# One ring of eight PSUM banks in place of two sets of four, and an earlier load of edge weights

**Profiler page.** One profiled execution on the slowest core, in us unless ns is written; L12 is line 12 of the kernel. 1 busy time (PEld: TensorE's weight loads), 2 busy tenths in 40 slices (PEclk: granted clock), 3 DMA queues, 4 the chain that ended last, 5 costly groups with the idle time before them and its releaser, 6 DMA issues.

```text
span 692.0 us, 12544 instructions
## 1 busy us (share of the span) xinstructions
PE 636.5 (92%) x4744; PEld 468.2 (68%) x4744; DVE 510.2 (74%) x1224; ACT 294.0 (42%) x538; POOL 83.6 (12%) x48
## 2 busy tenths in 40 slices
PE   4675999999989989999998998999999899999997
PEld 3432575778756776668756686586885578676886
DVE  6999877996479954799467984689747996558732
ACT  4144384354252642535415362254624364223720
POOL 2426002001120020200202002020022002000000
PEclk9888899999998999999999999999999999999999
DMA  8984960009940099302990059800796009500701
GB/s 318 230 326 92 333 123 1 1 1 197 262 182 1 1 222 291 129 1 31 235 346 29 1 103 201 337 1 1 151 238 251 1 1 229 107 1 0 183 2 62
DMA packets 146221, 90.38 MB, mean 131 GB/s; under 512 B 134768, under 2 KB 135408, under 8 KB 141168
## 3 DMA queue, kind: packets, MB, share of 16 engines
q1 hardware_dynamic: 146160, 89.54, 49.5%
HBM read 47.58 MB, written 8.39 MB: 81 GB/s over the span
## 4 chain that ended last, share of the span: by engine, by line
DVE 33%; PE 32%; SPq 11%; DMA 8%; issue 7%; ACT 7%; DVEq 0%; ACTq 0%
PE narrow L463 9%; SPq L241 8%; PE narrow L475 7%; PE wide L432 7%; DVE incidence L719 6%; DVE junk L728 5%; PE wide L416 4%; DMA edge_weights<-adj 4%; DMA z<-z_split_ring 3%; PE narrow L451 3%; DVE stat L704 3%; DVE z L785 2%; SPq L248 2%; DVE stat L789 2%; DVE h_split L710 2%
## 5 line engine op out<-in xcount | busy, mean ns | idle before, releaser
L463 PE MATMUL narrow<-xw_split,incidence 128*128 128x256 f16 x1024 | 118.4, 279 | 9.5 <-DVE edge_means L824 9.5
L463 PEld LDWEIGHTS narrow<-xw_split,incidence 128*128 128x128 bf16 x1024 | 101.9, 100 | 26.1 <-DVE edge_means L824 10.8
L416 PE MATMUL wide<-incidence_t,edge_means 128*128 128x512 bf16 x512 | 115.1, 386 | 3.9 <-DVE edge_means L862 3.9
L475 PE MATMUL narrow<-edge_means,incidence_t 128*128 128x256 f16 x1024 | 114.1, 273 | 1.5 <-DVE residual L843 1.5
L475 PEld LDWEIGHTS narrow<-edge_means,incidence_t 128*128 128x128 bf16 x1024 | 99.7, 98 | 16.1 <-DVE residual L843 3.1
L397 PE MATMUL narrow<-h_split,incidence 128*128 128x257 f16 x448 | 99.0, 273 | 4.7 <-DVE edge_means L862 4.6
L511 ACT ACTIVATE edge_means<-narrow,edge_inverse 128x256 f16<-128x256 f32 x124 | 57.4, 475 | 105.0 <-PE narrow L463 64.7
L728 DVE SCALAR_TENSOR_TENSOR junk<-incidence,edge_weights 128x1024 f32<-128x1024 bf16 x64 | 77.7, 1215 | 28.9 <-DMA edge_weights<-adj 28.9
L399 PE MATMUL narrow<-h_split,incidence 128*128 128x256 f16 x448 | 98.9, 273 | 0.0
L416 PEld LDWEIGHTS wide<-incidence_t,edge_means 128*128 128x128 f16 x512 | 50.6, 99 | 65.4 <-DVE edge_means L862 5.3
L451 PE MATMUL narrow<-w_split,z 128*128 128x256 f16 x768 | 87.7, 276 | 7.7 <-issue 6.7
(11 more groups left out here) (89 smaller groups left out, 640.2 us busy)
## 6 DMA issues: line engine op xcount, KB each, us to landing
adj_in<-adj SPq DMA_DIRECT2D x32, 1024.0 KB, 11.7
out<-residual SPq DMA_DIRECT2D x32, 256.0 KB, 2.8
x_in<-x SPq DMA_DIRECT2D x7, 1024.0 KB, 6.6
edge_weights<-adj SPq DMA_DIRECT2D x8, 512.0 KB, 4.9
x_in<-x SPq DMA_DIRECT2D x2, 512.0 KB, 4.6
z<-w2t SPq DMA_DIRECT2D x1, 512.0 KB, 5.6
z<-w1t SPq DMA_DIRECT2D x1, 512.0 KB, 8.3
incidence_t<-incidence SPq DMA_TRANSPOSE x32, 5.4
```

The lines of the kernel that those rows point to most:

```text
L416: last = nc.tensor.matmul(wide[j][:, :], edge[:, et, part, P * dt:P * (dt + 1)], inc_t[:, b.slot, 4 * half:4 * (half + 1), et, :], start=( ...
L463: last = nc.tensor.matmul(acc[:, 0:DOUT], inc[:, b.slot, ct, P * et:P * (et + 1)], xw[:, ct, part, :], start=(ct == 0 and part == HI), sto ...
L475: last = nc.tensor.matmul(acc[:, 0:DOUT], inc_t[:, b.slot, ct, et, :], edge[:, et, part, :], start=(et == 0 and part == HI), stop=(et == T ...
```

**Starting point.**

| what | before |
|---|---|
| time, median of 3 runs (lowest to highest) | 691.65 us (691.07 to 693.44) |
| the profiled execution: its span | 692.0 us |
| PE busy | 636.5 us, 92% of the span |
| DVE busy | 510.2 us, 74% |
| ACT busy | 294.0 us, 42% |
| mean granted TensorE clock | 0.973 of full speed |

**Task.**

```python
h = relu(layernorm(x))                                 # C=1024 nodes, 256 features
H = (adj != 0);  w = adj[:, 0, :]
Dn = 1 / (H @ w);  Be = 1 / H.sum(axis=nodes)
def conv(x, W, b):
    m = Be * (H.T @ (x @ W.T))                         # edge means
    return Dn * (H @ m) + b
h = layernorm(relu(conv(h, W1, b1))) * gamma + beta    # 512 features
out = conv(h, W2, b2) + x                              # 256 features
```

**Change tried.** All eight banks become one ring. A function `bank` gives each tile the bank of its place in PE's order of tiles (44 tiles for a batch), modulo 8, so a tile reuses the bank of the tile eight places before it. PE waits for that tile's drain, and the readers on ACT and DVE take the bank from the same function. On SyncE the load of the edge weights of batch b+2 moves from behind the transposes of b+2 to the head of the step. The loop over pairs of batches stays.

```diff
-        narrow = [... psum_tensor(f"narrow{i}", [P, BANK], F32) for i in range(4)]
-        wide = [... psum_tensor(f"wide{i}", [P, BANK], F32) for i in range(4)]
+        acc_ring = [... psum_tensor(f"acc{i}", [P, BANK], F32) for i in range(RING)]   # RING = 8
+        def bank(stage, b, i):
+            first = isinstance(b.loop, int) and b.offset == 0
+            opening = isinstance(b.loop, int) and b.offset < 2
+            last = isinstance(b.loop, int) and b.offset == N - 1
+            k = b.offset
+            if stage == "A":
+                at = (0, 2 * T + 4)[k] if opening else 8 * T + PER_BATCH * (k - 2)   # PER_BATCH = 44, T = 8
+            elif stage == "B":
+                at = T if first else 4 * T + 4 + PER_BATCH * (k - 1)
+            elif stage == "C":
+                at = T + 4 if first else 6 * T + PER_BATCH * (k - 1)
...
+            return acc_ring[(at + i) % RING]
@@ SyncE, step(b)
+                if turn_h:
+                    load_edge_weights(b.next(2))
                 for q in range(QUARTERS):
...
                 if turn_h:
                     for q in range(QUARTERS):
                         transpose_inc(b.next(2), q)
-                    load_edge_weights(b.next(2))
@@ PE, stage A
-                        acc = take_narrow(b, et, t1_ready, out_ready, b.next(-2))
+                        pe.wait_ge(out_ready, b.next(-2).count(T, et + 1))
@@ PE, stage B
-                        pe.wait_ge(c_drained, b.count(T, 5 + j - T))
+                        pe.wait_ge(xf_ready, b.next(-1).count(T, j + 1))
@@ PE, stage C
-                    if t >= 4:
-                        pe.wait_ge(c_drained, b.count(T, t - 3))
+                    if not (isinstance(b.loop, int) and b.offset == 0):
+                        pe.wait_ge(t2_ready, b.next(-1).count(T, t + 1))
@@ PE, stage D
-                        acc = take_narrow(b, t, xf_ready, t1_ready, b.next(1))
+                        pe.wait_ge(t1_ready, b.next(1).count(T, t + 1))
@@ PE, stage E
-                    acc = take_narrow(b, et, t2_ready, xf_ready, b)
+                    if final:
+                        pe.wait_ge(xf_ready, b.count(T, et + 1))
+                    elif et < 4:
+                        pe.wait_ge(xf_ready, b.count(T, et + 5))
+                    else:
+                        pe.wait_ge(pt_ready, b.next(1).count(4, et - 3))
@@ PE, stage F
-                    acc = take_narrow(b, ct, out_ready, t2_ready, b)
+                    if final:
+                        pe.wait_ge(t2_ready, b.count(T, ct + 1))
+                    else:
+                        pe.wait_ge(c_drained, b.next(1).count(T, ct + 1))
```

More of the change, by code:

```diff
@@ L92, in hypergraph_block @@
     ZRING = 6
+    RING = 8
+    BIAS_BANK = 7
+    PER_BATCH = 5 * T + 4
     with ExitStack() as ctx:
@@ L142, in hypergraph_block @@
         beta_cols = z[:, 6, :].rearrange("p (t m) -> p t m", m=P)
-        narrow = [ctx.enter_context(nc.psum_tensor(f"narrow{i}", [P, BANK], F32)) for i in range(4)]
-        wide = [ctx.enter_context(nc.psum_tensor(f"wide{i}", [P, BANK], F32)) for i in range(4)]
-        first_banks = wide + narrow
+        acc_ring = [ctx.enter_context(nc.psum_tensor(f"acc{i}", [P, BANK], F32)) for i in range(RING)]
+        def bank(stage, b, i):
[9 more added lines that the diff above has]
+                at = T + 4 if first else 6 * T + PER_BATCH * (k - 1)
+            elif stage == "D":
+                at = 3 * T + 4 + PER_BATCH * k - (T if last else 0)
+            elif stage == "E":
+                at = 5 * T + PER_BATCH * k - (T + 4 if last else 0)
+            else:
+                at = 7 * T + PER_BATCH * k - (2 * T + 4 if last else 0)
+            return acc_ring[(at + i) % RING]
         x_loaded = sem("x_loaded")
@@ L353, in _ @@
         def _(pe):
-            def take_narrow(b, t, own, before, b_before):
-                if t >= 4:
[L358 to L361, removed]
             def first_stage_a():
@@ L374, in first_stage_a @@
                         pe.wait_ge(h0_ready, ct // GT + 1)
-                    acc = first_banks[et]
-                    if ct == 0 and acc is narrow[3]:
+                    acc = bank("A", b, et)
+                    if ct == 0 and et == BIAS_BANK:
                         pe.wait_ge(bias_read, 1)
@@ L391, in stage_a @@
                     if opening:
-                        acc = take_narrow(b, et, t1_ready, t1_ready, None)
+                        pe.wait_ge(c_drained, et + 1)
                     else:
-                        acc = take_narrow(b, et, t1_ready, out_ready, b.next(-2))
+                        pe.wait_ge(out_ready, b.next(-2).count(T, et + 1))
+                    acc = bank("A", b, et)
                     cols = slice(P * et, P * (et + 1))
@@ L410, in stage_b @@
                     if not (isinstance(b.loop, int) and b.offset == 0):
-                        pe.wait_ge(c_drained, b.count(T, 5 + j - T))
+                        pe.wait_ge(xf_ready, b.next(-1).count(T, j + 1))
+                    acc = bank("B", b, j)
                     for et in range(T):
@@ L415, in stage_b @@
                         for part in (HI, LO):
-                            last = nc.tensor.matmul(wide[j][:, :], edge[:, et, part, P * dt:P * (dt + 1)],
+                            last = nc.tensor.matmul(acc[:, :], edge[:, et, part, P * dt:P * (dt + 1)],
                                                     inc_t[:, b.slot, 4 * half:4 * (half + 1), et, :],
@@ L426, in stage_c @@
                     pe.wait_ge(pt_ready, b.count(4, max(2 * (t // 4 + 1), min(t + 1, 4))))
-                    if t >= 4:
-                        pe.wait_ge(c_drained, b.count(T, t - 3))
+                    if not (isinstance(b.loop, int) and b.offset == 0):
+                        pe.wait_ge(t2_ready, b.next(-1).count(T, t + 1))
+                    acc = bank("C", b, t)
                     k = 0
@@ L431, in stage_c @@
                         for left, right in ((HI, HI), (HI, LO), (LO, HI)):
-                            last = nc.tensor.matmul(wide[t % 4][:, :], pt[:, dt, left, P * t:P * (t + 1)],
+                            last = nc.tensor.matmul(acc[:, :], pt[:, dt, left, P * t:P * (t + 1)],
                                                     w1s[:, dt, right, :], start=(k == 0), stop=(k == 3 * DT - 1))
@@ L442, in stage_d @@
                     if final:
-                        acc = take_narrow(b, t, xf_ready, out_ready, b.next(-1))
+                        pe.wait_ge(out_ready, b.next(-1).count(T, t + 1))
                     else:
-                        acc = take_narrow(b, t, xf_ready, t1_ready, b.next(1))
+                        pe.wait_ge(t1_ready, b.next(1).count(T, t + 1))
+                    acc = bank("D", b, t)
                     if t % QT == 0:
@@ L456, in stage_e @@
             def stage_e(b):
+                final = isinstance(b.loop, int) and b.offset == N - 1
                 for et in range(T):
-                    acc = take_narrow(b, et, t2_ready, xf_ready, b)
+                    if final:
[4 more added lines that the diff above has]
+                        pe.wait_ge(pt_ready, b.next(1).count(4, et - 3))
+                    acc = bank("E", b, et)
                     for ct in range(T):
@@ L468, in stage_f @@
             def stage_f(b):
+                final = isinstance(b.loop, int) and b.offset == N - 1
                 for ct in range(T):
-                    acc = take_narrow(b, ct, out_ready, t2_ready, b)
+                    if final:
+                        pe.wait_ge(t2_ready, b.count(T, ct + 1))
+                    else:
+                        pe.wait_ge(c_drained, b.next(1).count(T, ct + 1))
+                    acc = bank("F", b, ct)
                     for et in range(T):
@@ L482, in _ @@
             for ht in range(HT_):
-                last = nc.tensor.matmul(narrow[3][:, 0:DOUT], beta_cols[:, ht, :], w2f[:, ht, :],
+                last = nc.tensor.matmul(acc_ring[BIAS_BANK][:, 0:DOUT], beta_cols[:, ht, :], w2f[:, ht, :],
                                         start=(ht == 0), stop=(ht == HT_ - 1))
@@ L555, in drain_b @@
                 dt, half = j % 2, j // 2
-                copy(pt[:, dt, HI, BANK * half:BANK * (half + 1)], wide[j][:, :], scale=PT_SCALE).then_inc(pt_hi, 1)
+                copy(pt[:, dt, HI, BANK * half:BANK * (half + 1)], bank("B", b, j)[:, :], scale=PT_SCALE).then_inc(pt_hi, 1)
             def phase_b(b, bx):
@@ L602, in phase_e @@
                     act.wait_ge(e_done, b.count(T, et + 1))
-                    copy(edge[:, et, HI, :], narrow[et % 4][:, 0:DOUT], scale=be[:, b.slot, et:et + 1]).then_inc(t2_hi, 1)
+                    copy(edge[:, et, HI, :], bank("E", b, et)[:, 0:DOUT], scale=be[:, b.slot, et:et + 1]).then_inc(t2_hi, 1)
             def t1_hi_part(b, et):
                 act.wait_ge(be_step, b.count(2 * T, 2 * et + 2))
-                bank = first_banks[et] if isinstance(b.loop, int) and b.offset == 0 else narrow[et % 4]
```

(22 more changed lines are left out.)

**After the run.** The edit saved 3.4% of the run time.

The kernel became faster: 669.27 us (median of 4 runs, 668.47 to 672.14), against 692.55 us for the kernel before in the same comparison. The ratio is 0.9659, with a 95% interval of 0.9627 to 0.9692.

The account below looks back on a forecast made before the run. The prediction took TensorE, busy 92% of the span, to bound the steady state. From 691.65 us it took 16.4 us of bank waits, giving 675.3 us, and left about 1.2 us for reappearing waits: 676.5 us, range 671 to 685 us.

Parts of the forecast that it names:

- TensorE's waits for banks in stages E, A, F and D: TensorE waiting for bank drains: 9.5 us in E, 4.6 in A, 1.5 in F, 0.8 in D; all 16.4 us won.
- waits that reappear: About 1.2 us left for new waits, at D for the transposes of z or in the opening.
- That time is VectorE's, not TensorE's, so I don't add it; it gives slack: VectorE's 28.9 us of waits for edge weights: the earlier load removes them, but no gain is added to the sum.
- the cause of VectorE's lateness: Edge weights arriving behind four transposes, for which VectorE's degrees wait 28.9 us in all; the earlier load attacks this.
- TensorE bounds the steady state: TensorE is busy 92% of the span and its matmuls stay as they are.
- So the change can only win what TensorE now waits for the drain of a bank: Limits the whole gain to TensorE's waits for drains of banks four tiles behind, together 16.4 us.
- the loop's head: Head of stage D: 6.7 us without releaser, two occurrences of 3.4 us, taken as the loop's back edge, which stays.
- The feared slower end: Ring ties C to E's drains, F to C's; TensorE waits 1 us more per batch, about 700 us; slower: 0.05.

**Why the prediction was right in direction and wrong in size and in cause.**

**The main cause.** The kernel became faster mainly because the edge weights arrive in time. With the load at the head of the step alone, and the old banks, the kernel took 675.83 us against 693.82 us: 18.0 us. Load and ring together took the time from 692.55 to 669.27 us: 23.3 us. The ring alone, with the weights loaded at their old place, gave 7.1 us (686.7 us). Added to the early load it gives the difference of the two ratios, 0.9745 and 0.9659: 0.0086 of 692 us, about 6 us.

**Right: that TensorE's waits would fall, and by about how much.** The prediction summed TensorE's waits for banks in stages E, A, F and D to 16.4 us and left 1.2 us for waits that reappear. The waits of E, A and F, 15.6 us in all, fell to nothing. Stage D's, loop head included, went from 7.7 to 5.8 us. All of TensorE's waits fell by 17.7 us; 15.2 us were forecast. That the size came so near is partly luck, since the part credited with it did not do it alone: with the ring alone all waits summed to 50.2 us, against 51.8 us before, and with the load alone to 39.8 us. The prediction let the load keep the ring's waits at zero, and the ring does need it for that. It missed that the load does most of the work without the ring.

**Wrong step, for the cause: "That time is VectorE's, not TensorE's, so I don't add it; it gives slack".** VectorE waited 28.9 us in all for edge weights queued behind four transposes, and this was put down as slack of an engine that was off the path. It was the cause of stage E's waits, the largest of those that were credited to the ring. VectorE stood up to 6.0 us among its tiles of stage D, and came late to the tiles of B and then of E: four such waits of 3.9 to 6.0 us were each followed by a stop of TensorE in E that was 2.8 to 2.9 us shorter than the wait. The load alone took E's waits from 9.5 us to none with four banks; and with the early load, giving stage E its old distance of four back left the time at 670.71 us, the same as 669.27 us within the intervals. The prediction itself named the weights "the cause of VectorE's lateness"; it did not ask whether removing that cause was enough. The profile of before points the same way. The chain of work that ended last gave TensorE only 32%, VectorE 33% and SyncE's queue 11%, and it ran through the transposes and the edge weights. So "TensorE bounds the steady state" was too strong. More banks alone left that chain nearly as it was (36%, 34% and 9%).

**Wrong step, for the size: "So the change can only win what TensorE now waits for the drain of a bank".** The sum counted idle time alone. TensorE's busy time fell too, by 6.5 us, with the same matmuls; 5.2 us of it in stage E (118.4 to 113.2 us). Before, stops of stage E of 3.10 and 2.79 us were followed by matmuls at the lower of the two clocks, 1.2 GHz: the halves of a stage behind them took 10.03 and 8.73 us instead of 7.16 us. So the stop of 3.10 us cost 6.0 us. This term, put at nothing, is most of the miss: with it the forecast of 676.5 us would have been 670.0 us. The lower clock was in the profile before, as a mean of 0.95 in each of the two stretches of 75 us that hold those stops, and the sum did not use it. The Trainium skill, in "TensorE: Matmul & The Clock Gate", under "HAM oscillation — how this bites in real kernels", reckons half of the time at the lower clock as lost. The trace agrees: the granted clock around the stop of 3.10 us was 0.57, 0.50 and 0.57 in three stretches of 2.5 us, which makes 3.4 us lost, part of it while the engine stood, against 2.9 us measured on the matmuls.

**Wrong in a smaller term: the loop's head.** Two gaps of 3.4 us without a releaser were taken as a fixed cost of the loop. After the change they were 2.7 and 1.7 us. The trace puts the 2.7 us down to a drain by VectorE, but the drain that the waiting tile needs had ended 5.8 us before that gap began. With the load alone they were 3.2 us each. With both parts, but stage A waiting again for its own tile four places back, they were 3.2 us each again, and the kernel took 676.2 us. So the gaps are longer where A, the stage ahead of them, waits for its own tiles, and the ring took those waits away. What TensorE does in the gap no run shows. The Trainium skill, in "Runtime: NRT & Kernel Launch", "Instruction fetch mechanics", says that a taken branch to a page that isn't loaded stalls the engine while the page is fetched.

**The feared slower end did not come, but something like it lies in the ring alone.** The prediction feared that a ring ties stages together, so that a late VectorE would be met further on, at the drains of other stages. Where VectorE stayed late, in the run with the ring alone, E's waits fell to 0.4 us but 12.8 us appeared at the head of A. TensorE waited there not for a bank, as feared, but for incidence tiles that VectorE had not made yet. A longer ring alone moved the wait from the bank to the data, and the kernel was still 7.1 us faster than before.

In sum: 23.3 us measured against 15.2 us forecast. In the profiled spans the missing part is 6.5 us of busy time and 17.7 - 15.2 = 2.5 us of waits.

**What to carry to other kernels.**

Before adding buffers in front of a late engine, find out why it is late. An idle time of that engine with a DMA as its releaser is a candidate for the whole chain, and a short experiment that removes it alone tells more than the sum of the bottleneck's waits. A deeper ring lets TensorE run further ahead, but a lateness whose cause stays was met again here at the next operand. Depth paid where VectorE was late for a moment and caught up: in stage A of the kernel after it began to drain late, and then drained a tile every 1.29 us, while TensorE took 1.77 us to fill one. When a wait on TensorE goes, look at the clock after it as well, and count what the matmuls lost there.

**What the runs showed of the hardware that was not expected.**

Stops of similar length were not always followed by the lower clock. In the kernel before, the stop of 3.10 us in stage E was followed by a granted clock of 0.50 to 0.57, and the one of 3.37 us at the loop's head by 1.00; the second gap at the loop's head, of 3.33 us, was followed by 0.76 and 0.56. Stretches around the gap without the drop, in the kernel before (columns as in the stretches above):

```profile
257.50:260.00 2.50, 0.00 (x0) 1.00 1.27 96
260.00:262.50 2.50, 1.99 (x19) 1.00 1.28 217
```

In the kernel after, a gap of 2.67 us was followed by a lower clock:

```profile
250.00:252.50 2.50, 0.16 (x2) 1.00 1.07 133
252.50:255.00 2.50, 2.50 (x17) 0.66 1.49 225
255.00:257.50 2.50, 2.50 (x17) 0.66 0.86 186
```

The other runs agree. In the first of these lines, from the run with the ring alone, the granted clock stayed at 1.00 behind the gap; in the second, from the run with load and ring in which stage E waits again for its own tile four places back, it fell to 0.50, and the same 96 matmuls took 1.67 us longer:

```profile
253.64 10.65 PE L468 MATMUL acc<-w_split,z 128*128 128x256 f16 x96 [2.91 <-issue]
...
251.03 12.32 PE L469 MATMUL acc<-w_split,z 128*128 128x256 f16 x96 [2.39 <-DVE edge_means L890]
```

So the length of one stop does not decide it in these traces.
